# A two-layer graph kernel: no GpSimd drains, padding spread over the tables, wide slots for the first columns, 220 pairs of tiles

## The diff under test

Every block is opened with `no_gpsimd_drain=True`. The empty slots of layer 0 point to rows 25 p + (0 to 19) for partition p, those of layer 1 to 128 rows of their own behind the table. In `project0` the first group has 48 columns instead of 64, and its slots are found by operations over all 25 bins at once; the second group keeps the loop over bins. `G0_N` is no longer rounded up to a multiple of 8: 220 pairs instead of 224. The scatters of list 1 share one pair of semaphores over the stages, which are waited for at the end of `project1` alone; `gate` issues 57 of them instead of 60.

```diff
+NARROW = 48
+SLOT_GROUPS = (slice(0, NARROW), slice(NARROW, EC))
-G0_N += -G0_N % 8
-SCATTERS_GATE = 60
+SCATTERS_GATE = 57
+SPREAD = 20
...
-        block = ctx.enter_context(nc.Block())
+        block = ctx.enter_context(nc.Block(no_gpsimd_drain=True))
...
+def scatters_landed(pool, s_scat):
     for half in range(2):
-        pool.wait_ge(s_scat[half], 16 * sum(n // RUN % 2 == half for n in range(end - begin)))
+        pool.wait_ge(s_scat[half], 16 * sum(t // RUN % 2 == half for t in range(EC)))
...
+            nc.gpsimd.iota(spots[:].rearrange("p (a b) -> p a b", b=SPREAD), [[0, G0_TILES // SPREAD], [1, SPREAD]], base=0,
+                           channel_multiplier=NN // P, allow_small_or_imprecise_dtypes=True).then_inc(s_const, 1)
...
-            o.done(nc.vector.memset(pad1[:], float(NN)))
+            o.done(nc.vector.memset(pad1[:], float(B1 * G1_BINS)))
+            dve.wait_ge(s_const, 9)
+            o.settle()
+            o.done(nc.vector.tensor_copy(pad[:].rearrange("p (t f) -> p t f", f=4)[:, :, 0], spots[:]))
+            o.done(nc.vector.tensor_scalar(pad1[:], pad1[:], k["number"][:], None, ALU.add))
...
+            o.done(nc.vector.memset(fresh[:], 1.0))
+            o.settle()
+            o.done(nc.vector.memset(fresh[:, :, 0:1], 0.0))
+            o.done(nc.vector.tensor_tensor(wide[:], spread(bin_of0[:, 0:NARROW].unsqueeze(1), P, G0_BINS, NARROW),
+                                           spread(k["iota"][:, 0:G0_BINS].unsqueeze(2), P, G0_BINS, NARROW), ALU.is_equal))
+            o.settle()
+            o.done(nc.vector.tensor_copy(edge[:], wide[:, :, 0]))
...
+            def slots_of_all_bins(g):
+
+                flat = [t.rearrange("p b c -> p (b c)") for t in (fresh[:], wide[:])]
+                ranks = running[:].rearrange("p r c -> p (r c)")[:, 0:G0_BINS * NARROW]
+                by_bin = ranks.rearrange("p (b c) -> p b c", b=G0_BINS)
+                o.done(nc.vector.tensor_tensor(wide[:, :, 0], edge[:], first[:, 0:G0_BINS], ALU.add))
+                o.settle()
+                o.done(nc.vector.tensor_tensor_scan(ranks, flat[0], flat[1], 0.0, ALU.mult, ALU.add))
+                o.settle()
+                o.done(nc.vector.tensor_copy(wide[:, :, 0], edge[:]))
+                o.done(nc.vector.tensor_copy(first[:, 0:G0_BINS], by_bin[:, :, NARROW - 1]))
+                o.settle()
+                o.done(nc.vector.tensor_tensor(wide[:], wide[:], by_bin, ALU.mult))
+                o.settle()
+                o.done(nc.vector.tensor_reduce(slot[:, g], wide[:].rearrange("p b c -> p c b"), AX, ALU.add))
...
+            sp.dma_start(k["table1"][B1 * G1_BINS:, :], zrow[:]).then_inc(s_zero, 16)
...
-            "table1": dram("table1", [B1 * G1_BINS, ROW1]),
+            "table1": dram("table1", [B1 * G1_BINS + P, ROW1]),
...
+        nc.clear_and_free_semaphores(s_scat1)
+        nc.all_engine_barrier(sem_only=True)
```

More of the change, by code:

```diff
@@ L30 @@
 EVEN = 112
-SLOT_GROUPS = (slice(0, 64), slice(64, EC))
+NARROW = 48
+SLOT_GROUPS = (slice(0, NARROW), slice(NARROW, EC))
 ROW = D + H
@@ L50 @@
 RUN = 4
-SCATTERS_GATE = 60
+SCATTERS_GATE = 57
 SCATTERS_EARLY = 230
 NOWHERE = 200.0
+SPREAD = 20
+assert G0_TILES % SPREAD == 0 and (P - 1) * (NN // P) + SPREAD <= NN
 E0 = 16
@@ L235, in scatter_records @@
     starts = [g.start for g in groups]
-    for n, t in enumerate(range(begin, end)):
-        run = n // RUN
+    for t in range(begin, end):
+        run = t // RUN
         if t in starts:
             pool.wait_ge(s_rows, starts.index(t) + 1)
-        if run >= 2 and n % RUN == 0:
+        if run >= 2 and t % RUN == 0:
             pool.wait_ge(s_scat[run % 2], 16 * RUN * (run // 2))
@@ L305, in stage_project0 @@
         column = m.sb("column", [P, 1])
+        wide = m.sb("wide", [P, G0_BINS, NARROW])
+        fresh = m.sb("fresh", [P, G0_BINS, NARROW])
+        edge = m.sb("edge", [P, G0_BINS])
         bin_of0 = m.sb("bin_of0", [P, EC], BF16)
@@ L318, in stage_project0 @@
         pad1 = m.sb("pad1", [P, 2 * G1_N])
+        spots = m.sb("spots", [P, G0_TILES])
         zrow = m.sb("zrow", [P, D])
@@ L464, in _ @@
                            ).then_inc(s_pad, 1)
-            pool.wait_ge(s_const, 6)
+            pool.wait_ge(s_const, 7)
             nc.gpsimd.affine_select(out=k["ident"][:], in_=k["ident"][:], compare_op=ALU.not_equal, fill=1.0, base=0,
@@ L474, in _ @@
             scatter_records(pool, k["sorted0"], row0, record0, s_scat, 0, EC, s_rows, SLOT_GROUPS)
+            scatters_landed(pool, s_scat)
         @block.scalar
@@ L550, in _ @@
             o.done(nc.vector.memset(record0[:], 0.0))
-            dve.wait_ge(s_const, 8)
+            dve.wait_ge(s_const, 9)
             o.done(nc.vector.tensor_scalar(slot[:, ELAST:], k["iota"][:, 0:EC - ELAST], float(P), float(P * G0_TILES + P - 1), ALU.mult, ALU.add))
@@ L573, in _ @@
                        start[:, 0:G0_BINS], k["one"], G0_SIZE, G0_BINS)
[L574 to L579, removed]
+            def slots_of_all_bins(g):
[12 more added lines that the diff above has]
+                o.done(nc.vector.tensor_reduce(slot[:, g], wide[:].rearrange("p b c -> p c b"), AX, ALU.add))
+            for n, g in enumerate(SLOT_GROUPS):
+                if n == 0:
+                    slots_of_all_bins(g)
+                else:
+                    with dve.Fori(0, G0_BINS // RB) as b:
+                        o.enter(b, 3 * RB)
+                        rank_slots_bins(o, slot[:, g], bin_of0[:, g], first, mask[:, :, g], running[:, :, g], ones[:, g], k["iota"], b * RB, RB)
+                        o.leave(G0_BINS // RB)
                 o.settle()
@@ L714, in _ @@
             mm = nc.tensor.matmul
-            pe.wait_ge(s_const, 8)
+            pe.wait_ge(s_const, 9)
             pe.wait_ge(s_cnt, 1)
@@ L889, in turns @@
                     step(i * RING + q, q, i)
+            for s in range(G0_N // RING * RING, G0_N):
+                step(s, s % RING, s // RING)
             for s in tail:
-                step(G0_N + s, s, None)
+                step(G0_N + s, (G0_N + s) % RING, None)
         @block.vector
@@ L972, in step @@
                     o.enter(i - 1, 2 * RING)
-                if not (first and s < 1 or over and q > 0):
+                if not (first and s < 1 or over and s > G0_N):
                     weigh(s - 1, (q - 1) % RING)
@@ L1119, in stage_gate @@
         s_row = m.sem("bin_starts_turned")
-        s_scat = [m.sem(f"scattered{i}") for i in range(2)]
         s_v = m.sem("vector_steps")
-        block = ctx.enter_context(nc.Block())
+        block = ctx.enter_context(nc.Block(no_gpsimd_drain=True))
         @block.sync
@@ L1131, in _ @@
         def _(pool):
-            scatter_records(pool, k["sorted1"], k["row1"], k["record1"], s_scat, 0, SCATTERS_GATE)
+            scatter_records(pool, k["sorted1"], k["row1"], k["record1"], k["s_scat1"], 0, SCATTERS_GATE)
         @block.scalar
@@ L1340, in _ @@
                         in_=k["all_rows"][:, t, :], in_offset=None).then_inc(s_sent, 16)
-            scatter_records(pool, k["sorted1"], k["row1"], k["record1"], s_scat, SCATTERS_GATE, SCATTERS_EARLY)
+            scatter_records(pool, k["sorted1"], k["row1"], k["record1"], k["s_scat1"], SCATTERS_GATE, SCATTERS_EARLY)
         @block.sync
@@ L1710, in _ @@
             extra = B1 * G1_BINS - NN
-            sp.dma_start(k["table1"][NN:, :], zrow[0:extra, :]).then_inc(s_zero, 16)
+            sp.dma_start(k["table1"][NN:B1 * G1_BINS, :], zrow[0:extra, :]).then_inc(s_zero, 16)
             sp.dma_start(k["score1"][NN:, :], zrow[0:extra, 0:2 * H]).then_inc(s_zero, 16)
+            sp.dma_start(k["table1"][B1 * G1_BINS:, :], zrow[:]).then_inc(s_zero, 16)
             rows = k["table1"][0:NN, :].rearrange("(p t) d -> p t d", p=NP)
@@ L1724, in _ @@
             sp.dma_start(k["score1"][0:NN, :].rearrange("(p t) d -> p t d", p=NP), score[:]).then_inc(s_zero, 16)
-            sp.wait_ge(s_zero, 64)
+            sp.wait_ge(s_zero, 80)
             sp.wait_ge(s_tab, 16 * TN)
@@ L1738, in _ @@
                                     pattern=[[MD, HC], [0, MD]], channel_multiplier=-1).then_inc(s_same, 1)
-            scatter_records(pool, k["sorted1"], k["row1"], k["record1"], s_scat, SCATTERS_EARLY, EC)
+            scatter_records(pool, k["sorted1"], k["row1"], k["record1"], k["s_scat1"], SCATTERS_EARLY, EC)
+            scatters_landed(pool, k["s_scat1"])
         @block.scalar
@@ L2115, in _ @@
             by_lane = k["score1"].rearrange("(n k) c -> n (k c)", n=B1)
-            rows_of = k["table1"].rearrange("(n k) d -> n k d", n=B1)
+            rows_of = k["table1"][0:B1 * G1_BINS, :].rearrange("(n k) d -> n k d", n=B1)
             out_of = k["attended1"].rearrange("(n k) d -> n k d", n=B1)
@@ L2766, in dram @@
             return nc.dram_tensor(f"mid_{name}", shape, F32, kind="Internal").ap()
+        s_scat1 = [nc.alloc_semaphore(f"keep_scattered{i}") for i in range(2)]
         k = {
+            "s_scat1": s_scat1,
```

## The program it belongs to

```python
# layer 0: per edge, one row of feats is read at dst and added up at src
score = a_s[:, src] + a_d[:, dst] + aw_e[:, None] * elem[None, :] + ab[:, None]
w = jnp.exp(-jax.nn.relu(score / 20.0))
pooled = seg_sum(w * feats[:, dst], src);  out = pooled / seg_sum(w, src)
...
# layer 1: per edge, one row of x_lin is read at src and added up at dst, softmax over the edges of a node
alpha = jax.nn.leaky_relu(a_src[src] + a_dst[dst], NEG_SLOPE)
ex = jnp.exp(alpha - segment_max(alpha, dst)[dst])
out = segment_sum(x_lin[src] * ex / denom[dst], dst)
```

## Baseline

| | before |
|---|---|
| median time | 3126.22 us |
| profiled execution | 3125.34 us, span 3123.6 us |
| GpSimd (POOL) busy | 1834.4 us, 59% |
| VectorE (DVE) busy | 1897.8 us, 61% |
| TensorE (PE) busy | 1675.9 us, 54% |
| gathers of `edges0` (line 879) | 448, mean 967 ns |
| gathers of `edges1` (line 2136) | 488, mean 1000 ns |
| scatters of list 0 / list 1 (line 242) | 391 / 391, mean 1064 / 1017 ns |
| last scatter of `project0` / first transfer of `edges0` | 589.82 us / 597.62 us |
| last VectorE operation of `gate` (line 156) | 1291.96 us |

### Its profile

One profiled execution on the slowest core, in us unless ns is written; L12 is line 12 of the kernel. 1 busy time (PEld: TensorE's weight loads), 2 busy tenths in 40 slices (PEclk: granted clock), 3 DMA queues, 4 the chain that ended last, 5 costly groups with the idle time before them and its releaser, 6 DMA issues. The chain is left out here.

```text
span 3123.6 us, 53282 instructions
## 1 busy us (share of the span) xinstructions
PE 1675.9 (54%) x12473; PEld 1228.9 (39%) x12474; DVE 1897.8 (61%) x5653; ACT 816.7 (26%) x2575; POOL 1834.4 (59%) x1835
## 2 busy tenths in 40 slices
PE   0487443066666664239993188524444445321697
PEld 0254332044444443226662166313433444311465
DVE  8775999287777766212223722777777777665422
ACT  0153110044444431013331233002333333221221
POOL 2777777677777775677723377307777777700000
PEclk9998666588888865569997588766666566655899
DMA  7010000333333362333323100016444444942100
GB/s 205 9 23 15 1 2 1 127 114 106 106 106 106 106 93 26 111 120 85 86 86 109 32 21 21 4 25 130 105 106 105 105 106 104 85 45 72 31 17 25
DMA packets 169943, 225.17 MB, mean 72 GB/s; under 512 B 77843, under 2 KB 129210, under 8 KB 169753
## 3 DMA queue, kind: packets, MB, share of 16 engines
q0 software_dynamic: 74752, 140.02, 20.4%
q1 hardware_dynamic: 95126, 84.45, 9.5%
HBM read 185.16 MB, written 39.18 MB: 72 GB/s over the span
## 5 line engine op out<-in xcount | busy, mean ns | idle before, releaser
L2136 POOL DMA_INDIRECT e_rows<-mid_table,e_rec x488 | 488.2, 1000 | 260.4 <-issue 137.7
L879 POOL DMA_INDIRECT e_rows<-mid_table,e_rec x448 | 433.0, 967 | 156.5 <-issue 96.6
L242 POOL DMA_INDIRECT mid_sorted<-p_record,p_row x391 | 416.0, 1064 | 171.7 <-issue 122.5
L242 POOL DMA_INDIRECT mid_sorted<-keep_record,keep_row x391 | 397.7, 1017 | 146.7 <-issue 121.9
L1039 PE MATMUL e_ps_A<-e_rows,e_hot 128*125 128x260 f32 x896 | 328.6, 502 | 0.0
L2392 PE MATMUL e_ps_mT<-keep_ident,e_marked 128*128 128x128 f32 x488 | 118.3, 424 | 197.8 <-DVE e_marked L2160 197.8
L1039 PEld LDWEIGHTS e_ps_A<-e_rows,e_hot 128*125 128x125 f32 x896 | 200.1, 248 | 27.7
L2354 ACT ACTIVATE e_acc<-e_state 128x66 f32 x488 | 126.1, 258 | 259.4 <-ACT e_acc L2354 214.0
L1024 PE MATMUL e_ps_T<-e_identb,e_hot 128*125 128x128 bf16 x454 | 88.5, 286 | 192.4 <-DVE e_hot L900 190.3
L1400 DVE COPY x_hidden<-x_ps_h 128x512 f32<-128x512 f32 x64 | 44.2, 691 | 229.5 <-PE x_ps_h L1429 229.5
L2392 PEld LDWEIGHTS e_ps_mT<-keep_ident,e_marked 128*128 128x128 f32 x488 | 95.7, 223 | 202.2 <-issue 202.2
(11 more groups left out here) (521 smaller groups left out, 4080.3 us busy)
## 6 DMA issues: line engine op xcount, KB each, us to landing
e_rows<-mid_table,e_rec POOLq DMA_INDIRECT x936
mid_expert_in<-p_zrow SPq DMA_DIRECT2D x1, 8192.0 KB
w<-in_L_ffn_w SPq DMA_DIRECT2D x16, 512.0 KB
x_w<-in_L_ffn_w SPq DMA_DIRECT2D x16, 512.0 KB
x_xs<-mid_expert_in SPq DMA_DIRECT2D x64, 128.0 KB
x_b<-in_L_ffn_b SPq DMA_DIRECT2D x64, 128.0 KB
mid_expert_out<-x_y SPq DMA_DIRECT2D x64, 128.0 KB
mid_sorted<-p_record,p_row POOLq DMA_INDIRECT x391
```

Source lines behind the costliest of these rows:

```text
L242: pool.indirect_dma_start(out=to, out_offset=bass.IndirectOffsetOnAxis(ap=row[:, t:t + 1].bitcast(U32), axis=0), in_=record[:, t, :], in_o ...
L879: pool.indirect_dma_start(out=rows[:, s % RING * 2 + j, :], out_offset=None, in_=k["table"], in_offset=bass.IndirectOffsetOnAxis(ap=rec[:, ...
L2136: pool.indirect_dma_start(out=rows[:, j, q, :], out_offset=None, in_=k["table1"], in_offset=bass.IndirectOffsetOnAxis(ap=rec[:, i * TG + q ...
```

## A guess before measuring

The prediction took GpSimd's indirect transfers, about 1.26 us each, to set the pace where the change acts. Its savings, 13 + 9 + 4 + 10 + 13 + 19 = 68 us, gave 3058 us, range 3042 to 3082.

## Measured

New time over old: 0.9738, so faster.

The changed kernel takes 3043.6 us (median of 4 runs, 3035.72 to 3048.8) against 3125.95 us before (the three runs given above and a fourth), a ratio of 0.9738 with a 95% interval of 0.9714 to 0.9761. Measured again later, the same two kernels gave 3045.36 and 3130.05 us, 0.9730 (0.9714 to 0.9746). The forecast was 3058 us with a range of 3042 to 3082: the time fell as forecast, by 82 us where 68 were forecast.

A forecast was written before the change was run, and what follows sets the result against it.

The forecast's parts named there:

- Empty slots: Both edge loops: empty tiles gathered from one row make transfers lag behind GpSimd; spreading them over rows gives -13 and -19 us.
- the first term: First edge loop: with empty slots spread over rows, transfers lag only two or three microseconds, -13 us.
- First list: First stage's start: wide operations bring the first scatter from 52.35 to 39, other columns' slots come in time, -13 us.
- Drains: No drain, landing wait and three scatters in the gate, -9 us; no drain at first stage's end, -4; elsewhere hidden.
- Pairs: First edge loop: four of 224 pairs go, two gathers each at 1.26 us, -10 us.
- strongest way to the other side: Lag from GpSimd's queue, scatters slowed by zeros, drains moved into barriers, with new preparation and added barrier: 3133 us.

## Review

### Why the prediction was right, and by how much too small

The time fell by 82 us mainly because the empty slots no longer read one table row. With that alone put into the kernel before, the first edge loop fell from 606.8 to 586.0 us and the second from 730.2 to 708.1: 43 of the 82.6 us of span. The rest is an earlier first scatter (12 us), eight gathers fewer (10 us), drains, a landing wait and three scatters that no longer end two stages (13 us), and variation.

**Empty slots.** The lists end in tiles of padding, for which both edge loops gather table rows all the same, all from one row. The forecast read the rise of the DMA share at the end of the first loop, with falling GB/s, as transfers that lag behind GpSimd because of that row, and put the two loops down for -13 and -19 us. The mechanism held. With one row put back in layer 0 alone, the stage went from 576.5 to 594.3 us, at 78 GB/s and a DMA share of 1.00 where it had been 107 and 0.37; in layer 1 alone from 708.1 to 736.3. With four rows, one for each 32 lanes, the loss was gone (576.9 us), with one row per tile and 20 rows in turn it was 5 us. What failed was the size of the first term: 13 us was forecast, 20.8 measured by the spread alone in the kernel before. The forecast let 11.8 us of the 24.77 us from the first loop's last gather to GpSimd's next work stand; 8.7 or 8.8 stayed, with or without a drain. Another 4.5 us it did not count at all, since it took GpSimd's own pace as untouched by the lag: the 448 gathers themselves, first start to last end, took 575.2 us before and 570.7 with the spread alone (1180.29 - 605.06 and 1175.60 - 604.92), and 23 of them were longer than 1.1 us where 8 were with the spread. In the second loop 21.0 us of the distance from the last gather to the last turn's work went (23.8 to 2.8), for 19 forecast; its lag of two or three microseconds was right (2.8), but it was taken from 22, where 23.8 pass from the last gather's start.

**First list.** The first scatter was to start at 39 us in place of 52.35, since the slots of the first 48 columns come from a few wide operations, and the stage to end 13 us earlier with it. It started at 40.58, 11.8 earlier: the scan took 2.66 us, just above the 1.3 to 2.6 allowed, the reduction 2.16, and new preparation moved the bins' bases by 4.0 us for 3.5 forecast. With the old loop over 64 columns put back alone it started at 53.98, and the stage was 12.5 us longer than in kernels whose scatters were busy as long. The second group's slots came in time, as forecast. The stage lost 19.8 us in the profile, 3 more than the 17 forecast with the drain's share: 11.8 at the first scatter, 4.6 behind the last, and 3.5 between them, where the scatters happened to be busy 4.2 us less (416.0 and 411.8 us). Kernels that change nothing here vary by as much, so that part is luck.

**Drains.** Without GpSimd's drains the forecast took 4 us off the end of the first stage, 9 off the gate (there with three scatters fewer and no wait for the last to land), and nothing elsewhere. Measured were 4.6 and 8.4. With the drains alone put back, the first stage's end took 6.85 us in place of 2.26, the gate 93.2 in place of 89.8, and no other stage moved. In the gate three scatters are worth 2.3 us (92.1 us with 60 and no drain), and the drain with the landing wait behind 60 scatters 6.1 to 6.4 (98.2 before, 98.5 with the spread alone, less 92.1). Put back one at a time, drain, three scatters and landing wait give 3.4, 2.3 and 0.2 us, less than the 8.4 together, since with 57 scatters VectorE ends 1.0 us after GpSimd and covers a part of each. The landing wait, which the forecast named among the causes, counts for nothing by itself there (90.0 us with it, 89.8 without); what it is worth behind 60 scatters was not measured apart from the drain.

**Pairs.** Four pairs of tiles fewer, eight gathers at 1.26 us, were to save 10 us; with the 224 pairs put back the first loop took 586.3 us in place of 576.5, 9.8 us.

**What was not forecast.** `project1` lost 4.6 us in the two profiles; it is not the change, since kernels without drains took between 313.5 and 318.2 us there, and the spread alone in the kernel before 314.3. So of the 14.6 us by which the span fell more than forecast, the two edge loops account for 10.3 and the varying scatters of `project0` and `project1` for 7.4, less 3.0 in other stages.

The forecast's strongest way to the other side had three parts. That the lag was GpSimd's queue is refuted by the four rows: same gathers, same queue, no lag. That the earlier scatters would be slowed by the zeros written meanwhile did not come, as nearly all of the earlier start reached the stage's end; nor were the drains only moved into the barriers, as they cost some 8 us at the ends of two stages when put back.

### What to carry to other kernels

Padding is data too: a padded gather index costs a full row read, and if all of them name one row, that row can set the pace. Look for a stretch at the end of a gather loop in which the DMA share rises while GB/s fall, and give the padding as many different rows as there are lanes (in the first loop four were enough). A drain, a landing wait or an extra transfer costs only in the stage whose last work it follows, so price each by the gap from that engine's last instruction to the next stage's first one; and before a single long VectorE operation is put beside GpSimd's transfers, look at how long they take there.

### What the runs showed of the hardware that I had not expected

One table row (1040 bytes in layer 0, 1056 in layer 1) is served at 78 to 82 GB/s, in both loops and for both tables, while the same loop with different rows moves 107 GB/s in the first loop and 101 to 105 in the second and has DMA engines to spare (share 0.37). With one row per tile it was 100 GB/s. The 128 rows that the second loop's padding reads are neighbours, and that does no harm.

A GpSimd indirect transfer that takes about 1 us can take more than 7 us beside a long VectorE operation, and ends about a microsecond after it. The gate of the changed kernel:

```profile
1155.03 1.00 POOL L244 DMA_INDIRECT mid_sorted<-keep_record,keep_row  x1 [8.76 <-POOLq L265]
...
1155.99 6.82 DVE L1200 TENSOR_TENSOR acc<-acc 125x6400 f32<-125x6400 f32 x1
1156.33 7.33 POOL L244 DMA_INDIRECT mid_sorted<-keep_record,keep_row  x1 [0.30 <-issue]
1162.85 6.82 DVE L1202 TENSOR_TENSOR keep_x<-keep_x,acc 125x6400 f32<-125x6400 f32 x1
1163.97 6.54 POOL L244 DMA_INDIRECT mid_sorted<-keep_record,keep_row  x1 [0.30 <-issue]
```

The second edge loop's first gather took 7.70 us beside a VectorE clearing of 5.45 us, which has no input at all, and 1.02 us once ScalarE did the clearing. The clearing's start is recorded 1.15 us after the gather's, when a gather of the usual length would already have ended, so that it was the cause rests on the run without it. Not every long operation does it. In the first edge loop's start a clearing of 5.47 us runs beside four gathers of 0.94 to 0.95 us each:

```profile
586.72 5.47 DVE L982 MEMSET acc<- 128x6500 f32 x1 [1.30 <-issue]
...
587.65 0.95 POOL L921 DMA_INDIRECT e_rows<-mid_table,e_rec  x1 [0.30 <-issue]
588.91 0.95 POOL L921 DMA_INDIRECT e_rows<-mid_table,e_rec  x1 [0.30 <-issue]
590.16 0.94 POOL L921 DMA_INDIRECT e_rows<-mid_table,e_rec  x1 [0.30 <-issue]
591.40 0.95 POOL L921 DMA_INDIRECT e_rows<-mid_table,e_rec  x1 [0.30 <-issue]
```

What makes the difference between the two clearings was not tried. The Trainium skill, page "SBUF — State Buffer", section "Who interferes with whom", says that a VectorE operation with two inputs in SBUF contends with a GpSimd instruction that reads SBUF but not with one that only writes it, and counts descriptor generation among the latter, as an inference. In the gate above, the product and the sum have two such inputs each, and the transfers beside them took 7.33 and 6.54 us. That speaks against the inference, at least for indirect transfers: these take their row numbers from a tile in SBUF, so it may be this read that is held up, and no run here separates the two.
